# A graph kernel on one core: float32r one-hot sums for 85 of 125 edge columns, spread over 32 steps, with ScalarE making three of each five one-hots

**Profile.** How to read it: one execution, slowest core, us unless ns; L and a number is a source line. 1 busy time by engine, 2 the same in 40 slices (tenths; PEclk the granted TensorE clock), 3 DMA queues, 4 the chain that set the end, 5 groups by cost and what they waited for, 6 DMA issues and landing times. The chain is left out here.

```text
span 23492.3 us, 297059 instructions
## 1 busy us (share of the span) xinstructions
PE 18684.8 (80%) x102430; PEld 12740.0 (54%) x102910; DVE 14139.2 (60%) x25420; ACT 2337.6 (10%) x5566; POOL 17143.7 (73%) x14646
## 2 busy tenths in 40 slices
PE   0688882789895288888888888669999997899997
PEld 0344441344442255555555555469999995555556
DVE  2788883455554255555565556457777772777772
ACT  0000000000000011111111111011111111111111
POOL 5777774777776688888888888578777760777775
PEclk9888885899997588888888888879999997999998
DMA  3222220122221111121121122122222221788884
GB/s 96 51 61 61 61 60 19 36 45 42 46 42 33 25 28 28 28 28 28 28 28 28 29 33 32 27 43 45 44 43 42 42 30 57 241 249 248 251 250 123
DMA packets 1907028, 1604.35 MB, mean 68 GB/s; under 512 B 725655, under 2 KB 1678134, under 8 KB 1888518
## 3 DMA queue, kind: packets, MB, share of 16 engines
q0 software_dynamic: 835216, 462.61, 14.5%
q10 hardware_dynamic: 821300, 579.22, 7.9%
q1 hardware_dynamic: 249154, 544.88, 7.1%
HBM read 904.48 MB, written 681.11 MB: 67 GB/s over the span
## 5 line engine op out<-in xcount | busy, mean ns | idle before, releaser
L1354 PE MATMUL node_sums<-placed_row,lane_values 128*128 128x392 bf16 (+1 forms) x33000 | 6134.0, 345 | 515.5 <-DVE placed_row L1342 514.8
L1412 POOL DMA_INDIRECT acc<-column_sums,sum_rows x3000 | 5374.1, 1791 | 1337.3 <-issue 1022.3
L804 POOL DMA_INDIRECT gathered<-gat_table,src_index x4810 | 4859.1, 1010 | 1497.0 <-issue 1471.9
L1354 PEld LDWEIGHTS node_sums<-placed_row,lane_values 128*128 128x128 bf16 (+1 forms) x33000 | 4255.6, 134 | 2101.1 <-DVE placed_row L1342 539.6
L1633 POOL DMA_INDIRECT gathered<-sheaf_table,src_index x3125 | 3400.7, 1088 | 960.6 <-issue 944.1
L1342 DVE TENSOR_SCALAR placed_row<-iota_rows_f,src_row 128x1568 bf16<-128x1568 f16 (+1 forms) x3250 | 2655.9, 841 | 1383.8 <-PE node_sums L1354 1351.7
L2418 POOL DMA_INDIRECT gathered<-message_table,src_index x2381 | 2376.7, 998 | 727.8 <-issue 725.4
L1011 PE MATMUL lanes_ps<-S,table_parts 128*128 128x512 bf16 x9600 | 2245.7, 393 | 359.9 <-DVE S L876 349.6
L1011 PE MATMUL lanes_ps<-code_onehot,table_parts 128*128 128x512 bf16 x9576 | 2198.3, 387 | 172.2 <-DVE code_onehot L876 159.4
L1011 PEld LDWEIGHTS lanes_ps<-S,table_parts 128*128 128x128 bf16 x9828 | 984.3, 101 | 1558.0 <-DVE S L876 321.7
L1011 PEld LDWEIGHTS lanes_ps<-code_onehot,table_parts 128*128 128x128 bf16 x9828 | 974.6, 100 | 1339.3 <-DVE code_onehot L876 161.6
(11 more groups left out here) (485 smaller groups left out, 22135.6 us busy)
## 6 DMA issues: line engine op xcount, KB each, us to landing
message_rows<-gathered ACTq DMA_DIRECT2D x250, 1600.0 KB
src_rows<-src_rows SPq DMA_DIRECT2D x150, 640.0 KB
src_rows<-src_rows SPq DMA_DIRECT2D x100, 960.0 KB
code_rows<-src_code_rows SPq DMA_DIRECT2D x360, 256.0 KB, 3.3
gat_rows<-scanned ACTq DMA_DIRECT2D x25, 3375.0 KB
gathered<-gat_table,src_index POOLq DMA_INDIRECT x4810
gat_rows<-scanned ACTq DMA_DIRECT2D x25, 2125.0 KB
start_values<-starts SPq DMA_DIRECT2D x50, 1062.5 KB
```

The source lines that it names most:

```text
L804: g.indirect_dma_start(G[b][:, j, :], None, tab, bass.IndirectOffsetOnAxis(ap=IX[b][:, j:j + 1], axis=0)).then_inc(s_g[b], 16)
L1354: last = pe.matmul(o.acc[:, m, 0:Q8 // 4], lane, o.OW[r][:, m * (Q8 // 4):(m + 1) * (Q8 // 4)], start=first(k, 1) and i == 0 and part == 0 ...
L1412: g.indirect_dma_start(self.acc[i], bass.IndirectOffsetOnAxis(ap=o.IXS[b][:, j:j + 1], axis=0), o.SV[b][:, j, :], None, compute_op=ALU.add ...
```

**Old kernel.**

- median of 3 runs: 23,427.24 us
- the profiled execution, its span: 23,494.02 us, 23,492.3 us
- busy over the span: TensorE 80%, VectorE 60%, ScalarE 10%, GpSimd 73%
- sheaf stage: starts of the reciprocal (L1805), one for each chunk: 25, from 8,093.5 to 14,868.3 us, so 282.3 us apart
- of 10,000 to 12,500 us, busy: TensorE 2,095.84, VectorE 1,473.81, ScalarE 264.50, GpSimd 2,018.04 us; granted TensorE clock 0.87
- TensorE in the 25 chunks, busy: first products (L1674), second products (L1667), turning (L1652), equality sums (L1687): 826.9, 816.3, 138.7, 697.9 us
- ScalarE, hidden rows (L1712), in the 25 chunks: 549.8 us

**Computes.**

```python
def _L1_gnn_ref(x, edge_index, W1, b1, W2, b2):      # HIDDEN = 64, d = 16
    src, dst = (edge_index[0], edge_index[1])
    xs, xd = (x[src], x[dst])
    def reflection(a, b):
        h = jax.nn.relu(jnp.concatenate([a, b], axis=1) @ W1.T + b1)
        return h @ W2.T + b2
    def householder(v):
        vn = v / jnp.maximum(jnp.linalg.norm(v, axis=1, keepdims=True), 1e-12)
        return jnp.eye(d, dtype=v.dtype)[None] - 2.0 * vn[:, :, None] * vn[:, None, :]
    F_s = householder(reflection(xs, xd))
    F_d = householder(reflection(xd, xs))
    L_sd = -jnp.einsum('eki,ekj->eij', F_s, F_d)
...
    coef = deg_inv_sqrt[src] * deg_inv_sqrt[dst]
    msg_s = coef[:, None] * jnp.einsum('eij,ej->ei', L_sd, xd)
    msg_d = coef[:, None] * jnp.einsum('eji,ej->ei', L_sd, xs)
    out = x - jnp.zeros_like(x).at[src].add(msg_s) - jnp.zeros_like(x).at[dst].add(msg_d)
    return jax.nn.relu(out)
```

**Patch.**

- In the sheaf stage 85 columns of each chunk instead of 70 go through one-hots and PSUM, and 40 instead of 55 through the equality result and GpSimd.
- The values are split in two float32r parts instead of three bfloat16 ones, so a tile is 2 x 4 matmuls; one-hots and lane values are float32r. There are four buffers for lane values and five for one-hots. Two of those lie over the node features X and H, which are stored to memory ahead of the stage and loaded again behind it.
- Of each five one-hots, ScalarE makes numbers 0, 2 and 4, in two passes (the distance |place - row| in bfloat16, then relu(1 - distance)), VectorE numbers 1 and 3 by a comparison.
- TensorE adds 65 tiles in the 32 steps of the products, two or three in each, ten under VectorE's reflections and ten behind the equality sums.
- The mask `same` of the scans is bfloat16 in all layers, and an unused matrix is gone.

```diff
-MT = 70
+MT = 85
 PARTS = 3
+BY_ACT = (0, 2, 4)
 F16 = mybir.dt.float16
...
-        self.lower = sb("lower", [P, P])
-        self.same = sb("same", [P, EP])
+        self.same = sb("same", [P, EP], BF16)
         self.sidx = sb("sidx", [P, EP], I32)
+        self.x_at = -(-nc.sbuf_base // 32) * 32
         self.X = sb("X", [P, NT, D])
         self.H = sb("H", [P, NT, D])
+        assert nc.sbuf_base == self.x_at + 8 * Q8
...
 
-    def src_bits(self, v, w, o, src, b):
+    def src_bits(self, v, w, o, src, b, sign=None, free=None):
 
         w(v.tensor_copy(o.LOI[:], src))
         w(v.tensor_scalar(o.LOI[:], o.LOI[:], 7, None, ALU.bitwise_and))
         w(v.tensor_copy(o.H8[:], o.LOI[:]))
         w(v.tensor_copy(o.LOI[:], src))
         w(v.tensor_scalar(o.LOI[:], o.LOI[:], 3, None, ALU.logical_shift_right))
-        w(v.tensor_copy(o.LO[b][:], o.LOI[:]))
+        if free is not None:
+            v.wait_ge(o.s_tile, free)
+        w(v.tensor_copy(o.LO[b][:], o.LOI[:]) if sign is None else
+          v.tensor_scalar(o.LO[b][:], o.LOI[:], sign, None, ALU.mult))
 
     def lanes(self, v, w, o):
...
+    def made(self, o, k, i):
+
+        mine = [r for r in range(ACCS) if (r in o.by_act) == (i % ACCS in o.by_act)]
+        return k * (o.mt // ACCS * len(mine)) + i // ACCS * len(mine) + mine.index(i % ACCS)
+
+    def mixed_act(self, a, o, k, b, i):
+
+        if i % ACCS not in o.by_act:
+            return
+        if not (first(k, 1) and i // ACCS == 0 and i % ACCS == o.by_act[0]):
+            a.wait_ge(o.s_mva, self.made(o, k, i))
+        if i // ACCS == 0 and i % ACCS == o.by_act[0]:
+            a.wait_ge(o.s_lo, k + 1)
+        self.nc.scalar.activation(o.OD[:], o.IO16[:], ACT.Abs, bias=o.LO[b][:, i:i + 1], scale=-1.0).then_inc(o.s_abs, 1)
+        a.wait_ge(o.s_abs, self.made(o, k, i) + 1)
+        if not (first(k, 1) and i < o.ring):
+            a.wait_ge(o.s_tile, k * o.mt + (i - o.ring + 1))
+        self.nc.scalar.activation(o.OW[i % o.ring], o.OD[:], ACT.Relu, bias=o.one[:], scale=-1.0).then_inc(o.s_mva, 1)
+
+    def mixed_dve(self, v, o, k, b, i):
+
+        if i % ACCS in o.by_act:
+            return
+        if not (first(k, 1) and i < o.ring):
+            v.wait_ge(o.s_tile, k * o.mt + (i - o.ring + 1))
+        v.tensor_scalar(o.OW[i % o.ring], o.IO16[:], o.LO[b][:, i:i + 1], None, ALU.is_equal).then_inc(o.s_mv, 1)
+
+    def tile_sum(self, pe, o, k, b, i, mixed=False):
 
         r = i % o.ring
         t, n = i // ACCS, o.mt // ACCS
         if i % ACCS == 0:
             pe.wait_ge(o.s_svh, k * n + (t + 1))
-        pe.wait_ge(o.s_mv, k * o.mt + (i + 1))
+        if not mixed:
+            pe.wait_ge(o.s_mv, k * o.mt + (i + 1))
+        else:
+            pe.wait_ge(o.s_mva if i % ACCS in o.by_act else o.s_mv, self.made(o, k, i) + 1)
...
-            self.tile_buffers(c, o, MT, [sb(f"placed_row{i}", [P, Q8], BF16)[:] for i in range(ACCS)], (MT - SG * ACCS) // ACCS - 1,
-                              V[:].rearrange("p c f -> p (c f)")[:, 0:Q8])
+            LANES, RING, STEPS = 4, 5, 4 * SG
+            parked = [nc.alloc_sbuf_tensor_at(f"placed_over_features{i}", [P, Q8], R32, offset=self.x_at + 4 * Q8 * i)[:] for i in range(2)]
+            self.tile_buffers(c, o, MT, parked + [sb(f"placed_row{i}", [P, Q8], R32)[:] for i in range(RING - len(parked))], LANES,
+                              V[:].rearrange("p c f -> p (c f)")[:, 0:Q8], 2, R32)
             o.IO16 = sb("iota_rows_f16", [P, Q8], F16)
+            o.s_lo, o.s_abs, o.s_mva = sem("src_rows_negated"), sem("distance_ready"), sem("onehot_ready_act")
+            s_park = sem("node_features_parked")
+            o.by_act = BY_ACT
+            park = [self.dram(f"parked_features{i}", (P, NT * D)) for i in range(2)]
+            o.OD = sb("row_distance", [P, Q8], BF16)
+            o.one = sb("one", [P, 1])
             assert MT % o.ring == 0 and MT2 % o.ring == 0
             parts_at = 2 * 16 * 2 * D
...
+            assert parts_at + 2 * MT * D <= CH * 2 * D
+            wide = flat[:, parts_at:parts_at + 2 * MT * D].rearrange("p (s c f) -> p s c f", s=2, f=D)
+            GAP, END = 10, 10
+            LOOP = MT - GAP - END
+            GROUPS = MT // ACCS
+            at_step = [range(n * LOOP // STEPS, (n + 1) * LOOP // STEPS) for n in range(STEPS)]
+            opened = [min(GROUPS - 2, -(-(at_step[min(4 * q + 7, STEPS - 1)][-1] + 1) // ACCS)) for q in range(SG)]
+            CNTB = sb("equal_counts", [P, EQC * 5])
+            CNT = CNTB[:, 0:EQC * 3].rearrange("p (c a) -> p c a", a=3)
+            FST, o.IXF = (CNTB[:, (3 + i) * EQC:(4 + i) * EQC] for i in range(2))
+            top_at = EQC * DW + MT * D
+            assert top_at + MT * D <= CP * 2 * D
+            top = V[:].rearrange("p c f -> p (c f)")[:, top_at:top_at + MT * D].rearrange("p (c f) -> p c f", f=D)
...
+                    for i, t in enumerate((self.X, self.H)):
+                        sp.dma_start(park[i], t[:].rearrange("p t d -> p (t d)")).then_inc(s_park, 16)
                     load(0, 0)
                     chunks(sp, NCH, 2, step, tail=1)
+                    sp.wait_ge(o.s_tile, NCH * MT)
+                    for i, t in enumerate((self.X, self.H)):
+                        sp.dma_start(t[:].rearrange("p t d -> p (t d)"), park[i]).then_inc(s_park, 16)
                     self.store_sums(sp, o, V[:].rearrange("p c f -> p (c f)"))
+                    sp.wait_ge(s_park, 64)
...
+                    def turn(k, q):
+                        if not first(k, 1) or q >= 1:
+                            pe.wait_ge(s_xt, k * SG + q)
+                        for i in range(4):
+                            last = pe.transpose(tp[:, i * P:(i + 1) * P],
+                                                XY[:, 16 * q + 4 * i:16 * q + 4 * i + 4, :].rearrange("p a f -> p (a f)"), self.ident[:])
+                        last.then_inc(s_t, 1)
+
+                    def second(k, n):
+                        q, j = n // 4, n % 4
+                        if j == 0 and (not first(k, 1) or q >= 1):
+                            pe.wait_ge(s_vc, k * SG + q)
+                        pe.wait_ge(s_r, k * STEPS + (n + 1))
+                        for i in range(4):
+                            last = pe.matmul(vp[:, (4 * i + j) * 32:(4 * i + j + 1) * 32], R[j % 2][:, i * P:(i + 1) * P],
+                                             W2b[:], start=i == 0 and j == 0, stop=i == 3 and j == 3, skip_group_check=True)
+                        last.then_inc(s_vm, 1)
+
+                    def equal_sums(k, g):
+                        pe.wait_ge(o.s_eq, k * o.sums + (g + 1))
+                        if not first(k, 1) or g >= 2:
+                            pe.wait_ge(o.s_sv, k * o.sums + (g - 1 if g >= 2 else 0))
+                        for j in range(ACCS):
+                            last = pe.matmul(pre[g % 2][:, j * DW:(j + 1) * DW], o.EQ[g % o.nq][:, j, :], VAL[:, g * ACCS + j, :],
+                                             start=True, stop=True)
+                        last.then_inc(o.s_sum, 1)
+
+                    def tiles(k, b, r):
+                        if not first(k, 1):
+                            for i in r:
+                                self.tile_sum(pe, o, k - 1, 1 - b, i, True)
+
                     def products(k, b):
                         pe.wait_ge(s_xy, k + 1)
...
+                        turn(k, 0)
+                        for n in range(STEPS):
+                            q, j = n // 4, n % 4
+                            if n == 0 and not first(k, 1):
+                                pe.wait_ge(o.s_sv, k * o.sums)
+                            if j == 0:
+                                pe.wait_ge(s_xt, k * SG + (q + 1))
+                            if not first(k, 1) or n >= 2:
+                                pe.wait_ge(s_r, k * STEPS + (n - 1))
+                            pe.matmul(pre[j % 2][:], W1z[:, j, :], XT[:], start=True, stop=True).then_inc(s_pre, 1)
+                            if j == 3 and q < SG - 1:
+                                turn(k, q + 1)
+                            tiles(k, b, at_step[n])
+                            if n:
+                                second(k, n - 1)
+                        second(k, STEPS - 1)
+                        tiles(k, b, range(LOOP, LOOP + GAP))
                         pe.wait_ge(s_val, k + 1)
                         for g in range(o.sums):
...
+                            equal_sums(k, g)
+                        tiles(k, b, range(LOOP + GAP, MT))
                     chunks(pe, NCH, 3, products)
                     for i in range(MT):
-                        self.tile_sum(pe, o, NCH - 1, (NCH - 1) % 2, i)
+                        self.tile_sum(pe, o, NCH - 1, (NCH - 1) % 2, i, True)
...
+                    def copy_xt(k, q):
+                        a.wait_ge(s_t, k * SG + (q + 1))
+                        if not first(k, 1) or q >= 1:
```

(131 more changed lines are left out.)

30 lines of the change are left out of this document (4 added, 26 removed).

**Estimate beforehand.** It took the TensorE and VectorE chain, 275 us a chunk, to become the limit after GpSimd: 7 us gained on some 23 chunks, 165 us, less about 25 us given back, predicting 23,290 us, range 23,080 to 23,450 us.

**After the run.** Change in run time: -1.6%.

| | before | after |
|---|---|---|
| median | 23,426.19 us (4 runs, 23,424.27 to 23,442.32) | 23,064.34 us (4 runs, 23,039.02 to 23,095.87) |
| after over before | | 0.9837, 95% interval 0.9825 to 0.9849 |
| busy over the span: TensorE, VectorE, ScalarE, GpSimd | 80, 60, 10, 73% | 79, 60, 27, 72% |
| starts of the 25 reciprocals | 8,093.5 to 14,868.3 us: 282.3 us apart | 8,049.7 to 14,422.2 us: 265.5 us apart |

The kernel is 1.6% faster (the quotient of the two medians alone is 0.9846, inside the interval). The sheaf stage works through 25 chunks of 125 edge columns, and each chunk has one reciprocal on VectorE, so the distance of the reciprocals is the time of a chunk. 24 distances of 16.8 us less are 402 us. From the last reciprocal to the first gather of the stage's run ends it takes 264.7 us before and 274.0 us after: the last chunk's longer tail gives back 9 us.

What follows compares the result with a forecast made beforehand.

Steps and rivals of the forecast that it cites:

- the cause of the gain: Sheaf stage: GpSimd's 125 gathers and 55 scatter-adds, 284 us, set the chunk distance; the change takes 15 scatter-adds from each chunk.
- Its further step: Sheaf stage: with GpSimd down to 254 us, the chain of TensorE and VectorE becomes the limit at 275 us a chunk.
- The loop of 32 steps: TensorE's loop in each chunk: 103 us of tiles plus products and turning, 165 us in all.
- 57 us of VectorE's work before the equality sums: VectorE from last vectors to first equality: 62.6 us before, less wait, one-hots and lane values, plus lane groups and float32r one-hots.
- the price of the loop's 65 tiles: TensorE in the loop: 65 tiles of 8 matmuls at 0.198 us each, 103 us.
- the two products and the turning: TensorE in the loop: about 60 us at the upper clock level, on average over both levels 66 us.
- its addition for stretches at the lower one: Loop's products and turning: averaging over both clock levels raises about 60 us to 66 us.
- The forecast's way to a slower kernel: Loop: 1.8 us ScalarE passes or unoverlapped waits give 288 us chunks, 23,590 us; chance of slower by over 0.2% 0.12.
- GpSimd's floor: Sheaf stage: after losing 15 scatter-adds GpSimd needs 254 us for each chunk.
- a fastest case of 22,800 us: Whole kernel: if TensorE's holes fill better than thought, GpSimd's 254 us is the floor, near 22,800 us.
- the forecast had 41 us: VectorE's 57 us before the first equality: TensorE has nothing for 41 us, as only ten tiles (16 us) lie there.
- 25 us to be given back: Sheaf stage: parking the features and the last chunk's 85 tiles, with no work beside them, cost about 25 us.

**Why the prediction had the direction right and the size wrong.**

**The main cause.** The kernel went from 23,426 to 23,064 us because GpSimd, whose work sets the distance of the sheaf stage's 25 chunks, adds 40 columns to memory in each instead of 55: chunks are 265.5 us apart instead of 282.3 us, 24 times. With 70 columns through one-hots, and so 55 scatter-adds, but all else of the change, chunks are 289.7 us apart and the kernel is 0.8% slower than before. The forecast named this as the cause of the gain: it read before that 125 gathers and 55 scatter-adds, 284 us of GpSimd, are the whole distance. That held. Its further step, that the limit then passes to another chain, did not.

**The loop of 32 steps was taken too long: this step failed.** The forecast said that with 15 scatter-adds less the limit passes to the chain of TensorE and VectorE, at 275 us: 6 us to the first tile (a tile is one column's one-hot product), 165 us of loop, 57 us of VectorE's work before the equality sums, 28 us of these sums and 19 us behind them. Measured in one chunk: from the gathered rows to the first tile 5.9 us, from the last vectors to the equality sums 57.0 us, the sums 27.8 us, from there to the next gathered rows 18.8 us. Each is right within 0.5 us, the 57 us by some luck: the forecast's own terms for it add to 56 us. The loop takes 8 x 18.9 us and one tile more, 153 us instead of 165, and the whole chain 262 us. So the limit did not pass to it: GpSimd, at 265.5 us, still sets the distance, and VectorE waits 3.3 us for it in each chunk.

Most of the 12 us is the price of the loop's 65 tiles. They were priced at 8 x 0.198 us, a mean over the whole third layer, where the granted clock is 0.94 (17,000 to 19,500 us) and one or two tiles at a time stand between other products; in the loop, but for its first 4 us, TensorE never stops, the granted clock is 1.00, and a further tile costs 1.44 us, 8 x 0.18: 94 us instead of 103. The other 3 us are the two products and the turning, 59 us instead of the 62 us that stood between 103 and 165: the 7.4 us for four steps that the forecast read at the upper clock held, and its addition for stretches at the lower one was not needed. With 275 us instead of 265.5 us for a chunk, 24 times 9.5 us = 228 us of the gain were not forecast, about the whole distance between 23,290 and 23,064 us.

**Spreading the tiles keeps the loop at this pace.** With the same work, but the tiles of four steps all in the first of them, four steps take 23.9 instead of 18.9 us and the kernel 24,121 us, 2.7% more than before: ScalarE has five one-hots of 3.36 us to make before it copies the row that TensorE waits for, and behind that wait TensorE works for 3 us at a mean granted clock of 0.57. This matters because ScalarE is nearly full there: a pass takes 1.60 us instead of the 1.51 us that was read from one activation of the same length, and ScalarE is busy for 112 of 120 us of the loop. The forecast's way to a slower kernel, ScalarE as the limit, did not come in: its passes run ahead by the five buffers, and TensorE has no gap.

**GpSimd's floor was taken too low.** This is the forecast's second miss. It gave GpSimd 254 us for a chunk after, with the mean times of before, and so a fastest case of 22,800 us; GpSimd takes 265.8 us. Its instructions don't keep their means: the gather went from 1.095 to 1.149 us, the scatter-add from 1.678 to 1.796 us, 11.5 us for each chunk. Next to an idle VectorE a gather takes 0.95 us before and after, with ScalarE busy too; beside one of VectorE's float32r comparisons it takes 1.33 us, beside one in bfloat16 it took 1.08 us. With one more of each five one-hots made by VectorE instead of ScalarE, the mean gather rises to 1.19 us, the distance of the chunks to 272.2 us, and the ratio to before from 0.9837 to 0.9887. So a float32r comparison costs GpSimd about 0.4 us, and 34 of them cost it more than 70 in bfloat16 did: 13.7 us against 4.5 us. Whether the output's type or the longer duration (1.06 us against 0.65 us) does it, no run tells apart. The two misses partly cancelled: with a chain of 262 us over a floor of 254 us chunks would be 262 us apart, still farther from the forecast 275 us than the measured 265.5 us. By the Trainium skill, page "SBUF — State Buffer", section "Who interferes with whom", VectorE and GpSimd share a pair of ports that is locked for a whole instruction, `tensor_scalar` is among those that may take it, a reduction never does, and ScalarE waits for no one. The trace agrees in its durations: 1.33 us beside the comparison, 0.94 us beside a reduction, 0.95 us beside ScalarE alone. The same section of the Trainium skill also has two-input instructions from SBUF block GpSimd's reads; beside the 4.32 us sum of two SBUF tiles single gathers took up to 4.63 us after. That the gathers are held by the lock and not by something else that goes with these instructions is argued from the durations; no run here shows the port itself.

**What is left.** GpSimd at 265.5 us and the other chain at 262 us now lie side by side. With half of the scatter-adds left out chunks are still 263.1 us apart. In that chain 33 us in each chunk are TensorE waiting behind ten tiles for VectorE's reflections, as forecast in kind (the forecast had 41 us; the measured 33 us and the first wait of 5.8 us make 39 us). The equality sums run at a granted clock of 0.50 behind this wait, as they did before behind one of 6.5 us. The forecast also took 25 us to be given back by the storing of the features and the last chunk's tiles. The tail of the last chunk gave back 9 us, and from the stage's first gather to its first reciprocal it takes 232.7 us instead of 246.8 us, so that nothing is left of this term; what made that first stretch shorter stays open.

**What to carry to other kernels.**

When an engine that is full loses work, sum the next chain with prices from stretches like the ones it will have, not from a mean over a whole stage: here a tile cost 1.44 us in the unbroken loop and 1.58 us by the mean, and over 65 tiles that is 9 us. And price the full engine's instructions again. GpSimd's indirect DMAs are lengthened by what VectorE runs beside them: 17 comparisons for each chunk given back from ScalarE to VectorE cost GpSimd 6.7 us, about as much as three of its scatter-adds.

**What the runs showed of the hardware that was not expected.**

- A VectorE comparison of 1,568 float16 places written as float32r takes 1.06 us and lengthens GpSimd's indirect DMA instructions by about 0.4 us; the same written as bfloat16 takes 0.65 us and cost about 0.06 us (4.5 us over 70, many of them in rows of up to five); with one comparison alone beside it a gather took 1.290 us after and 1.036 us before.
- ScalarE's passes over 1,568 places took 1.60 us with bfloat16 or float32r output and did not lengthen GpSimd's instructions (0.948 us in 516 cases with VectorE idle).
- Back to back at a granted clock of 1.00, eight float32r matmuls of 392 columns take 1.44 us, 0.18 us each. The equality sums, 130 short float32 matmuls, had a granted clock of 0.50 both before and after, though TensorE's records show it busy for all of the 27 us.
